# A gated delta layer beside a mixture of experts: 32x32 products on eight places of the array instead of four

## What was changed

`heads` gets an argument `by`: head h reads block h and writes block (h + by) mod 4. `sequences` makes a chunk's product alternating between sequences 0, 1 (bank k = 0, `by` 0) and 2, 3 (the next bank, `by` as given), so that eight tiles follow each other on eight places of the array. Pair products alternate two quarters in the same way. The blocks of sequences 2 and 3 are therefore turned in many tensors, and copies of the weights with turned blocks (`wv_far`, `wg_far`, `wo_far`, `wab_far`, `head_far`, `conv_far`) are made at the start. The chain now has banks 6 and 7, and the outputs go to the up products' banks 3 and 4: the product of `qg` moves from `chunk_first` into `chunk_last`, which waits until both banks are free, and the next up product waits until ScalarE has copied the outputs (`outputs_copied`). Some up and down products and ScalarE's gelu change places in the order. The convolution of the values is split in two halves, the turn of the keys in three pieces, and the squares keep four chunks. At the start the first input is loaded and its statistics are made ahead of the weights, and in the first round the second projection and the first convolution come earlier.

```diff
-BANK_Y, BANK_CHAIN, BANK_O = 5, 6, 7
+BANK_Y, BANK_CHAIN = 5, 6
...
-            def heads(n, out_bank, width, lhs, rhs, start, stop, at_=0):
-
-                lo = at_ * SEQ * VD + n * width
+            def heads(n, out_bank, width, lhs, rhs, start, stop, by=0):
+
+                lo = n * width
                 for h in range(H):
-                    r = slice(h * C, (h + 1) * C)
-                    ins = pe.matmul(ps[r, out_bank, lo:lo + width], lhs(r), rhs(r),
+                    r = block_of(h)
+                    ins = pe.matmul(ps[block_of(h + by), out_bank, lo:lo + width], lhs(r), rhs(r),
                                     start=start, stop=stop, skip_group_check=True)
                 return ins
 
+            def sequences(first_bank, part, lhs, rhs, by, first, last):
+
+                for n in range(2):
+                    for k in range(2):
+                        b = 2 * k + n
+                        ins = heads(2 * part + n, first_bank + k, VD, lambda r: lhs(r, b), lambda r: rhs(r, b),
+                                    first(n), last, by % H if k else 0)
+                return ins
...
-            def pairs(g, quarters):
+            def pairs(g, q):
 
                 pe.wait_ge(kq_ready.sem, kq_ready.at(g, 2))
-                for q in quarters:
-                    pe.wait_ge(*room(g, "pairs", q))
-                    hold()
-                    for n in range(8):
-                        cols = slice((8 * q + n) * C, (8 * q + n + 1) * C)
-                        ins = heads(n, bank_at[("pairs", g, q)][0], 2 * C, lambda r: conv[r, 1, cols],
-                                    lambda r: conv[r, 0:2, cols], True, True)
-                    ins.then_inc(filled(g, "pairs", q), 1)
+                for far in (0, 2):
+                    pe.wait_ge(*room(g, "pairs", q + far))
+                hold()
+                for n in range(8):
+                    for far in (0, 2):
+                        cols = slice((8 * (q + far) + n) * C, (8 * (q + far) + n + 1) * C)
+                        ins = heads(n, bank_at[("pairs", g, q + far)][0], 2 * C, lambda r: conv[r, 1, cols],
+                                    lambda r: conv[r, 0:2, cols], True, True, ON_TOKENS if far else 0)
+                        if n == 7:
+                            ins.then_inc(filled(g, "pairs", q + far), 1)
...
                 pe.wait_ge(s_ready.sem, s_ready.at(p, c + 1))
                 hold()
-                for b in range(SEQ):
-                    ins = heads(b, BANK_CHAIN, VD, lambda r: kg[r, b * NC_SEQ + c, :],
-                                lambda r: state[r, b, :], True, True)
-                ins.then_inc(ks_full.sem, 1)
-                if c:
-                    pe.wait_ge(o_ready.sem, o_ready.at(p, c))
-                    hold()
-                for b in range(SEQ):
-                    heads(b, BANK_O, VD, lambda r: qg[r, b * NC_SEQ + c, :], lambda r: state[r, b, :],
-                          b == 0, False)
+                sequences(BANK_CHAIN, 0, lambda r, b: kg[r, b * NC_SEQ + c, :], lambda r, b: state[r, b, :],
+                          ON_TOKENS, always, True).then_inc(ks_full.sem, 1)
...
             def chunk_last(p, c):
+
+                for b in BANKS_U:
+                    pe.wait_ge(free[b].sem, taken[b] + 1)
+                if p or c:
+                    pe.wait_ge(o_ready.sem, o_ready.at(p, c))
+                hold()
+                sequences(BANKS_U[0], 0, lambda r, b: qg[r, b * NC_SEQ + c, :], lambda r, b: state[r, b, :],
+                          ON_OUTPUTS, lambda n: n == 0, False).then_inc(oq_full.sem, 1)
 
                 pe.wait_ge(d_ready.sem, d_ready.at(p, c + 1))
                 if c == 0:
                     pe.wait_ge(pt_ready.sem, pt_ready.at(p, 1))
                 hold()
-                for b in range(SEQ):
-                    ins = heads(b, BANK_CHAIN, VD, lambda r: kend[r, b * NC_SEQ + c, :],
-                                lambda r: delta[r, b, :], True, True, at_=1)
-                ins.then_inc(ds_full.sem, 1)
-                for b in range(SEQ):
-                    ins = heads(b, BANK_O, VD, lambda r: pt[r, b * NC_SEQ + c, :],
-                                lambda r: delta[r, b, :], False, True)
-                ins.then_inc(o_full.sem, 1)
+                sequences(BANK_CHAIN, 1, lambda r, b: kend[r, b * NC_SEQ + c, :], lambda r, b: delta[r, b, :],
+                          -ON_TOKENS, always, True).then_inc(ds_full.sem, 1)
+                pe.wait_ge(oq_full.sem, oq_full.at(p, c + 1))
+                hold()
+                sequences(BANKS_U[0], 0, lambda r, b: pt[r, b * NC_SEQ + c, :], lambda r, b: delta[r, b, :],
+                          ON_OUTPUTS - ON_TOKENS, never, True).then_inc(o_full.sem, 1)
+
+            def outputs_copied(p, c):
+                pe.wait_ge(o_ready.sem, o_ready.at(p, c + 1))
...
                 for c in range(NC_SEQ):
                     if p is not None:
                         chunk_first(p, c)
-                    up(r, 2 * c)
+                    if c == 3:
+                        down(r, 4)
+                    else:
+                        up(r, 2 * c)
                     if p is not None:
                         chunk_middle(p, c)
                     if g is not None:
                         slot(g, c)
-                    if c >= 6:
+                    if c >= 5:
                         down(r, 2 * c - 2)
                     if p is not None:
                         chunk_last(p, c)
-                    if g is not None and c == 4:
-                        pairs(g, (2,))
+                    if p and c in (1, 2, 5):
+                        outputs_copied(p, c)
...
-                        pairs(g, (3,))
+                        pairs(g, 1)
+                    if p is not None and not (p and c in (1, 2, 5)):
+                        outputs_copied(p, c)
+                    if c == 3:
+                        up(r, 6)
                     up(r, 2 * c + 1)
...
                 for c in range(NC_SEQ):
+                    if c and c != 3:
+                        gelu(r, 2 * c - 1)
                     if p is not None:
                         delta_copy(p, c)
-                    if c and c != 3:
-                        gelu(r, 2 * c - 1)
                     if c != 3:
                         gelu(r, 2 * c)
...
                 cv = conv[:, b4, :].rearrange("p (s t) -> p s t", t=T)
+                runs = (slice(0, SEQ),) if b4 < 2 else (slice(0, SEQ // 2), slice(SEQ // 2, SEQ))
                 for i in range(PAD):
...
+                    for hf, s in enumerate(runs):
+                        ins = dve.scalar_tensor_tensor(out=cv[:, s, :], in0=raw[b4][:, s, i:i + T],
+                                                       scalar=taps(b4, hf)[:, i:i + 1], in1=cv[:, s, :],
+                                                       op0=ALU.mult, op1=ALU.add)
...
-                dve.transpose(kcol, chunks(conv[:, 1, :])).then_inc(kcol_ready.sem, 1)
+                keys = chunks(conv[:, 1, :])
+                dve.transpose(kcol[:, 0:NCH // 2, :], keys[:, 0:NCH // 2, :])
+                for to, of in pieces(ON_TOKENS):
+                    ins = dve.transpose(kcol[rows(to), NCH // 2:NCH, :], keys[rows(of), NCH // 2:NCH, :])
+                ins.then_inc(kcol_ready.sem, 1)
...
             statistics(0)
+            weights()
             new_hn(0)
```

## The computation

```python
xn = _layernorm(x)
# attention
h = _rmsnorm(_layernorm(xn, ln1_g, ln1_b), rms_in_w)
q, k, v = (_causal_conv_silu(h @ W, conv_w) for W, conv_w in ...)     # 4 taps
q, k = _l2norm(q) * Kd ** -0.5, _l2norm(k)
g, beta = -jnp.exp(A_log) * jax.nn.softplus(h @ Wa + dt_bias), jax.nn.sigmoid(h @ Wb)
def step(S, inp):                                                     # over the tokens
    q_t, k_t, v_t, g_t, b_t = inp
    S = S * jnp.exp(g_t)[..., None, None]
    delta = (v_t - jnp.einsum('bhk,bhkv->bhv', k_t, S)) * b_t[..., None]
    S = S + k_t[..., :, None] * delta[..., None, :]
    return S, jnp.einsum('bhk,bhkv->bhv', q_t, S)
o = _rmsnorm(o, o_norm_w) * jax.nn.silu(h @ Wg)
x1 = xn + o @ Wo
attn = jax.nn.gelu(_layernorm(x1, ln2_g, ln2_b) @ W2 + b2, approximate=False) + x1
# experts
up_r = jnp.einsum('th,reh->tre', xn, routed_up)
act = jax.nn.gelu(up_r, approximate=False) * gate[:, :, None]         # gate: top 4 of a softmax over 16
ffn = shared + jnp.einsum('tre,rhe->th', act, routed_down)
return x + attn + ffn
```

## Baseline

| | |
|---|---|
| time, median of 3 runs | 1033.43 us (1023.41 to 1033.86) |
| the profiled execution | 1028.91 us, span 1027.1 us |
| TensorE matmul / weight load | busy 888.4 us (86%) / 637.9 us (62%) |
| VectorE | busy 742.8 us (72%) |
| ScalarE | busy 603.2 us (59%) |
| GpSimd | busy 298.6 us (29%) |
| mean granted TensorE clock | 0.942 |
| chain that ended last | TensorE 54%, VectorE 21%, ScalarE 12%, issue 7%, DMA 4% |
| of that chain, by line | L1307 19%, L1326 19%, L1455 8% |

### One profiled run, no edit

The page is one execution under the profiler, slowest core; times in us unless marked ns, Lnnn a source line. Parts: engine busy times, 40 slices in busy tenths (PEclk is TensorE's granted clock), DMA queues, the critical chain, the costliest instruction groups (busy, mean ns, idle before and its releaser), DMA issues.

```text
span 1027.1 us, 43085 instructions
## 1 busy us (share of the span) xinstructions
PE 888.4 (86%) x19112; PEld 637.9 (62%) x19456; DVE 742.8 (72%) x1827; ACT 603.2 (59%) x1071; POOL 298.6 (29%) x380
## 2 busy tenths in 40 slices
PE   1676899899989999999999999989989899888864
PEld 1444576566666676666676676667676676666662
DVE  1476667788779777888789777878779586895351
ACT  3655577366946587466946687456946478223422
POOL 1040013332244213432244213342244123241241
PEclk9888899999999989999999989999999899987996
DMA  3115121331134021441134021431135011430100
GB/s 105 41 63 109 40 74 36 95 96 34 53 88 127 22 73 36 116 96 33 54 97 126 14 74 39 123 84 34 53 86 129 21 54 31 110 105 5 42 24 20
DMA packets 116936, 68.37 MB, mean 67 GB/s; under 512 B 71952, under 2 KB 97808, under 8 KB 116752
## 3 DMA queue, kind: packets, MB, share of 16 engines
q1 hardware_dynamic: 116752, 65.62, 23.5%
HBM read 52.49 MB, written 13.11 MB: 64 GB/s over the span
## 4 chain that ended last, share of the span: by engine, by line
PE 54%; DVE 21%; ACT 12%; issue 7%; DMA 4%; POOL 1%; SPq 1%; POOLq 0%; DVEq 0%; ACTq 0%
PE ps L1307 19%; PE ps L1326 19%; PE ps L1455 8%; DVE conv L935 4%; DVE raw L1218 3%; DVE raw L1219 3%; PE ps L1313 3%; PE ps L1514 2%; ACT raw L827 2%; DMA rl<-scratch_a_dram 2%; ACT conv L648 2%; PE ps L1359 2%; DVE vtok L1135 1%; DVE hid L1148 1%; DMA scratch_a_dram<-raw 1%
## 5 line engine op out<-in xcount | busy, mean ns | idle before, releaser
L1455 PEld LDWEIGHTS ps<-wdown,hid 128*128 128x128 f32 x1152 | 154.8, 203 | 51.5 <-issue 35.2
L1455 PE MATMUL ps<-wdown,hid 128*128 128x128 f32 x1152 | 166.2, 291 | 9.0 <-DVE hid L1148 8.5
L1307 PE MATMUL ps<-xnT,wup 128*128 128x512 f32 x288 | 161.6, 644 | 10.1 <-ACT raw L837 5.4
L552 POOL TENSOR_TENSOR og<-og,ogate 128x128 f32<-128x128 f32 x128 | 88.9, 715 | 147.5 <-DVE og L1179 147.5
L935 DVE SCALAR_TENSOR_TENSOR conv<-raw,vecs,conv 128x1024 f32<-128x1024 f32 x96 | 124.1, 1292 | 9.2 <-ACT conv L648 7.0
L813 ACT ACTIVATE delta<-ps 128x256 f32<-128x256 f32 x64 | 24.4, 380 | 180.0 <-PE ps L1326 180.0
L522 POOL TENSOR_TENSOR omr<-oms,small 128x4 f32<-128x4 f32 x64 | 24.2, 378 | 353.0 <-DVE oms L1172 353.0
L1307 PE MATMUL ps<-hn,wproj 128*128 128x512 f32 x192 | 104.9, 665 | 6.1 <-DVE hn L1067 3.2
L800 ACT ACTIVATE hid<-ps 128x512 f32<-128x512 f32 x144 | 81.0, 597 | 34.8 <-PE ps L1307 34.4
L1148 DVE TENSOR_TENSOR hid<-hid,gates 128x512 f32<-128x512 f32 x128 | 91.0, 717 | 12.3 <-ACT hid L800 12.0
L1319 PEld LDWEIGHTS <-ident_b 128*128 128x128 bf16 x344 | 35.1, 102 | 104.3 <-issue 33.5
(11 more groups left out here) (152 smaller groups left out, 1904.9 us busy)
## 6 DMA issues: line engine op xcount, KB each, us to landing
gates<-scratch_gate_dram SPq DMA_DIRECT2D x256, 128.0 KB, 2.9
xin<-in_x_dram SPq DMA_DIRECT2D x8, 512.0 KB, 4.6
xres<-in_x_dram SPq DMA_DIRECT2D x8, 512.0 KB, 4.8
scratch_a_dram<-raw SPq DMA_DIRECT2D x8, 512.0 KB, 3.1
rl<-scratch_a_dram SPq DMA_DIRECT2D x32, 128.0 KB, 3.5
scratch_t_dram<-raw SPq DMA_DIRECT2D x8, 512.0 KB, 3.1
rl<-scratch_t_dram SPq DMA_DIRECT2D x32, 128.0 KB, 3.5
out_dram<-xres SPq DMA_DIRECT2D x8, 512.0 KB, 3.9
```

The lines of the kernel that those rows point to most:

```text
L552: ins = pool.tensor_tensor(bchunk(og, v2, c), bchunk(og, v2, c), bchunk(ogate, v2, c), ALU.mult)
L1307: pe.matmul(bank(g, *job), lhs, rhs, start=True, stop=True).then_inc(filled(g, *job), 1)
L1455: ins = pe.matmul(ps[:, BANK_Y, t * P:(t + 1) * P], h[:, t * P:(t + 1) * P], wdown[:, m, :], start=(m == 0 and t == 0), stop=(m == BLKS - ...
```

## Expected

TensorE was taken to bound the steady rounds, busy 112.78 of 120 us. Half the gross saving less waits and VectorE work, plus the start, 50 - 13 - 3 + 5, about 39 us, gave 1033 to 994 us, range 950 to 1035.

## Timing with the edit

The kernel now needs 4.2% more time.

| | before | after |
|---|---|---|
| time, median of 4 runs | 1031.59 us (1023.41 to 1033.86) | 1073.43 us (1068.28 to 1080.51) |
| ratio, 95% interval | | 1.0419 (1.0364 to 1.0474) |
| span of the profiled execution | 1027.1 us | 1078.6 us |
| TensorE matmul busy | 888.4 us (86%) | 898.8 us (83%) |
| TensorE idle (span less matmul busy) | 138.7 us | 179.8 us |

The clock has two levels, 1 (2.4 GHz) and 0.5 (1.2 GHz), so the time at the lower one is twice the missing part of the span: 2 x 0.058 x 1027.1 = 119 us before, 2 x 0.118 x 1078.6 = 255 us after.

The account below looks back on a forecast made before the run.

Parts of the forecast that it names:

- The speed of the eight places: 32x32 products on TensorE: 9 to 10.3 ns per instruction, 80 to 93 us less for 320 products, 15 us for pairs.
- Half of the saving is kept, and all other work takes as long as before: Steady rounds: VectorE needs 98.54 of 120 us and alternates with TensorE, so 50 of about 100 us gross counts; merges unchanged.
- The waits cost 13 us: TensorE waits for ScalarE's copy and gelu on shared banks: at most 0.3 us in each of 64 chunks, 13 us taken.
- The extra VectorE work: The split convolution and the turns on VectorE cost some 3 us.
- The start: At the kernel's start the statistics no longer wait for the weights: about 5 us less.
- The way to the other side: Instructions sharing 32 array rows don't overlap, so nothing is gained: about 1045 us; chance of slower by over 1% 0.13.

## Afterwards

### Why the prediction was wrong

The kernel took 42 us more (1031.59 to 1073.43 us), not 39 less. The main cause is the pair of new waits for the banks that outputs and up products now share: put into the kernel before by themselves, with only the order of up and down products that they need and on four places, they cost 28 us, all of it idle time of TensorE. The eight places, which were to win 50 us against that, won nothing. They took 54 us off the 32x32 products, but with them the granted clock fell from 0.942 to 0.882, and all the other matmuls, unchanged in number and size, took 56 us more. As ratios, the waits alone make 1.030, all of the change but four places 1.031, and all of it 1.042; the intervals of the last two touch.

- **The speed of the eight places** was the first term: 9 to 10.3 ns per instruction instead of 18, for 320 products and the pairs, about 100 us. The mechanism was right: the places overlap, and inside a string of 32 instructions the starts follow in 7.7 ns, faster than forecast, against 14.0 on four. The size was nearly twice too large, for two reasons. The 18 ns came from the 0.58 us to the next full-size matmul, of which 0.11 us is the step to other work and stays, so that a product gains 0.20 us (0.58 to 0.38) and not 0.25 to 0.29. And one product of five, that of `ttb`, has turn 0 in the diff and gains nothing. The busy time of the other four products fell by 44 us, that of the pairs by 11; `ttb` took 2 more: 54 us.
- **Half of the saving is kept, and all other work takes as long as before**: this step failed outright. The sum had no term for the clock. (It also read the stretch from 480 to 600 us as one round; the rounds there took 113 to 118 us, which changes little.) TensorE's busy time rose by 10 us, as a down product took 314 ns instead of 291 and an up product 688 instead of 644. The mean granted clock of 0.882 means 255 us at 1.2 GHz, against 119 before. That this costs time, and does not only follow the waits, was shown by adding work: ten matmuls to a round that nobody reads, ahead of the long waits, brought the time at the lower level to 152 us and made the changed kernel 21 us faster (1073 to 1052 us). In the kernel before, which has little of it, four such matmuls gave 7 us. The Trainium skill's page TensorE: Matmul & The Clock Gate, section Part 1: The HAM clock gate, says that the default is the throttled state and that activity releases it; these runs agree, as added activity alone took the mean clock from 0.882 to 0.928.
- **The waits cost 13 us** was too little by half: 28 us (1063.84 against 1035.64, ratio 1.0222 to 1.0378), at an unchanged clock of 0.945. The forecast took 0.2 us, at most 0.3, for each of 64 chunks, beside a copy of 0.39 us. What it left out is that ScalarE's stream is in program order too: the copy, and the gelu that must empty the two banks, stand behind everything that ScalarE had to do first. In the last chunk of a round the copy stood behind four copies of a projection, the first of which waited 3.30 us for VectorE's convolution, and TensorE lost 2.63 us there at once. In the changed kernel TensorE waited 35.7 us for the copy and 15.3 for the gelu.
- **Taking the waits away is not enough.** With the outputs in free columns of the chain's banks 6 and 7, so without the two waits, and with three of the five products on eight places, the kernel took 1063 us at a clock of 0.899: here the low clock came without the waits. With four extra matmuls to a round as well it took 1034 us at 0.936, half a per cent above the kernel before. So even then the eight places brought no gain. That order has a cost of its own: VectorE's `resid` was waited for 32 us (10.5 before), as less of TensorE's work lies between `kg` and `ttb`.
- **The extra VectorE work** was put at 3 us. VectorE was busy 10 us longer (742.8 to 752.8 us); what of that reached the time no run shows apart.
- **The start** came as forecast, about 5 us less: VectorE's statistics began at 5.20 us instead of 11.49, and the second round opened at 119.5 us instead of 124.6.
- **The way to the other side** that the forecast named, no overlap on the same 32 rows, did not occur. The time went past its 1045 us by another way.

What stays open: whether eight places would pay with banks to spare for the outputs. All eight banks are in use, and the one other home for the outputs that was tried changes the order of the chain. Open is also why the clock falls with eight places. Gaps alone do not do it: with the waits and four places TensorE had 50 gaps of over 1 us, 95.5 us in all, at a clock of 0.945; the changed kernel had 49, 96.8 us, at 0.882. The clock fell with eight places, with and without the waits, and came back when full-size work was added; whether it is the shorter time that the 32x32 products take, or their lying on eight places, no run parts.

### What to carry to other kernels

When an engine that is busy nine tenths of the time gets less to do and its neighbours do not get faster, look at its granted clock before counting the gain: here the work that stayed grew by as much as was saved. A price per instruction that is read from the start of a string to the next work holds the step to that work too, which a faster string does not shorten. A wait for another engine's copy costs what stands ahead of that copy in the other engine's stream, not the copy's own duration; read that queue in the trace at each place of the wait. Before an order is rebuilt for speed, extra work ahead of the gaps is a cheap test of how much of the loss is the clock.

### What was not expected of the hardware

Adding work made three kernels faster. Four matmuls to a round gave 29 us in one kernel and 7 in another, where they took away 83 and 21 us at 1.2 GHz; ten to a round, which are more work themselves, gave 21 us in a third and took away 103. And TensorE pauses ahead of 32x32 instructions, sometimes in the middle of a string, with no wait in the profile: 19.6 us before, 24.0 after the change, 47.3 with the outputs in the chain's banks, and 24.9 there with the extra matmuls. What these pauses are was not looked into.
